# Spread the gated products over the picks, open with four products, and project values and outputs in half-precision parts

**Profiler page.** How to read it: one execution, slowest core, us unless ns; L and a number is a source line. 1 busy time by engine, 2 the same in 40 slices (tenths; PEclk the granted TensorE clock), 3 DMA queues, 4 the chain that set the end, 5 groups by cost and what they waited for, 6 DMA issues and landing times.

```text
span 1488.7 us, 29120 instructions
## 1 busy us (share of the span) xinstructions
PE 1349.9 (91%) x11024; PEld 740.0 (50%) x11024; DVE 1085.1 (73%) x2746; ACT 840.4 (56%) x1266; POOL 533.7 (36%) x638
## 2 busy tenths in 40 slices
PE   5687999999998999989999999989999899999697
PEld 3322565536654465535755356543654357553364
DVE  6993679857797578966789577975789667985534
ACT  5407773396635865287733966358752776339221
POOL 3203532254223542245322553235322453225143
PEclk8657999999999999999999999999999999999799
DMA  6001031200221021210222003211112102220031
GB/s 235 15 15 16 15 91 61 51 30 23 80 70 36 25 65 57 66 31 15 87 64 51 16 23 93 64 37 30 61 56 71 31 16 72 64 52 16 16 111 60
DMA packets 52207, 77.74 MB, mean 52 GB/s; under 512 B 6322, under 2 KB 26724, under 8 KB 51812
## 3 DMA queue, kind: packets, MB, share of 16 engines
q1 hardware_dynamic: 52068, 75.89, 17.5%
HBM read 66.95 MB, written 8.65 MB: 51 GB/s over the span
## 4 chain that ended last, share of the span: by engine, by line
PE 54%; DVE 22%; ACT 12%; issue 4%; DVEq 3%; POOL 2%; DMA 2%; SPq 0%; POOLq 0%
PE PS L568 12%; PE PS L556 12%; DVE CM L1346 8%; ACT UQ L986 7%; PE PS L712 7%; PE PS L486 4%; DVE hr L1156 3%; PE PS L503 3%; PE PS L456 3%; ACT UK L986 2%; POOL hp L1045 2%; PE PS L767 2%; PE PS L722 2%; PE PS L407 2%; DVEq L1148 1%
## 5 line engine op out<-in xcount | busy, mean ns | idle before, releaser
L1045 POOL TENSOR_TENSOR hp<-hr,hp 128x512 f16<-128x512 f32 (+1 forms) x200 | 236.9, 1184 | 623.6 <-ACT hp L843 560.3
L1346 DVE TENSOR_REDUCE CM<-PS 128x32 f32<-128x1024 f32 x320 | 377.3, 1219 | 29.3 <-PE PS L486 25.2
L568 PE MATMUL PS<-W,hp 128*128 128x256 f16 (+1 forms) x2400 | 315.1, 274 | 16.2 <-POOL hp L1045 15.7
L556 PE MATMUL PS<-x1T,W 128*128 128x512 f16 (+1 forms) x1200 | 314.2, 389 | 0.0
L568 PEld LDWEIGHTS PS<-W,hp 128*128 128x128 f16 (+1 forms) x2400 | 214.2, 98 | 104.0 <-POOL hp L1045 38.2
L843 ACT ACTIVATE hp<-hr 128x512 f16<-128x512 f32 (+1 forms) x178 | 112.7, 633 | 247.2 <-DVE hr L1156 229.7
L834 ACT ACTIVATE hr<-PS,CF 128x512 f32<-128x512 f32 (+1 forms) x200 | 137.0, 685 | 198.3 <-PE PS L556 193.0
L1156 DVE TENSOR_TENSOR hr<-hr,gB 128x512 f32<-128x512 f32 x176 | 126.1, 717 | 103.0 <-ACT hr L834 99.7
L556 PEld LDWEIGHTS PS<-x1T,W 128*128 128x128 f16 (+1 forms) x1200 | 108.7, 100 | 115.0 <-issue 38.7
L986 ACT ACTIVATE UK<-PS 128x1024 f32<-128x1024 f32 x160 | 153.4, 1041 | 10.8 <-PE PS L503 10.5
L986 ACT ACTIVATE UQ<-PS 128x1024 f32<-128x1024 f32 x160 | 150.4, 1042 | 1.6
(11 more groups left out here) (149 smaller groups left out, 1803.4 us busy)
## 6 DMA issues: line engine op xcount, KB each, us to landing
gB<-gates SPq DMA_DIRECT2D x64, 256.0 KB, 3.2
gB<-gates SPq DMA_DIRECT2D x32, 224.0 KB, 2.9
gB<-gates SPq DMA_DIRECT2D x32, 192.0 KB, 2.9
gB<-gates SPq DMA_DIRECT2D x32, 160.0 KB, 2.5
xT<-in_xT SPq DMA_DIRECT2D x8, 512.0 KB, 5.5
qET<-rows SPq DMA_DIRECT2D x16, 256.0 KB, 5.4
v<-in_x SPq DMA_DIRECT2D x8, 512.0 KB, 4.1
gB<-gates SPq DMA_DIRECT2D x32, 128.0 KB, 2.9
```

The source lines that it names most:

```text
L556: mm = pe.matmul(PS[0:w, BK_H[c % 2], :], W1[:, a, k, bass.ds(f0, w)], x1T[:, e, k, :], start=(n == 0), stop=(n == 5))
L568: mm = pe.matmul(PS[:, BK_Y + j // 2, (j % 2) * D:(j % 2 + 1) * D], hp[0:w, slot, a, j * P:(j + 1) * P], W2[0:w, e, bass.ds(c, 1), :].rear ...
L1045: nc.gpsimd.tensor_tensor(hp[0:w, slot, 1, :], hr[0:w, slot, :], hp[0:w, slot, 0, :], ALU.subtract).then_inc(pool_hp, 1)
L1346: nc.vector.tensor_reduce(dst, src, AX.X, ALU.max).then_inc(dve_cm, 1)
```

**Timings so far.**

- time, median of 3: 1489.6 us
- the profiled execution's own time: 1490.47 us
- its span: 1488.7 us
- TensorE busy: 1349.9 us (91%)
- VectorE busy: 1085.1 us (73%)
- ScalarE busy: 840.4 us (56%)
- GpSimd busy: 533.7 us (36%)
- chain that ended last, by engine: PE 54%, DVE 22%, ACT 12%, issue 4%, DVEq 3%

**Task.**

```python
# attention: 32 heads of 8, chunks of 32 keys
q, k = rope(x @ Wq.T), rope(x @ Wk.T);  v = x @ Wv.T
gate = einsum('bshd,bnhd->bhsn', q, kmean)         # mean key of each chunk
gate = where(future, -1e30, where(own_chunk, 1e30, gate))
sel = any(one_hot(top_k(gate, 4)))                 # the picks
p = softmax(where(sel & causal, q @ k.T / sqrt(8), -1e30))
o = p @ v
o = o * rsqrt(mean(o*o) + 1e-6) * o_norm_weight * sigmoid(x @ Wg1.T @ Wg2.T)
x = layernorm(x + o @ Wo.T)
# experts: 2 shared and 16 routed of width 176, 4 of 16 per token
out = x + sum_shared(relu(x @ w1 + b1) @ w2 + b2)
scores = sigmoid(x @ centroids.T) + bias;  gating = top 4 of scores, normed
out += sum_e gating[:, e] * (relu(x @ w1[e] + b1[e]) @ w2[e] + b2[e])
x = layernorm(x + out)
```

**Modification.** The values' and the output projection are made from half-precision high and low parts, three products for each single-precision one, with weights scaled by 64. ScalarE makes the high part of the next input beside two chunks of the reduction stage, GpSimd the low part; for the output projection ScalarE copies the heads to the high part and VectorE subtracts. The gates and the biases' rows are doubled in the partitions (98 rows in place of 34), so that four products replace eight. In the picks a gated product stands after both halves of `best`, after `select(j, 0)` and after `select(j, 1)`, and what is left of chunks 3 to 10 comes behind the last pick. At the start the products for queries and keys come before those for the values.

```diff
         xT = sb("xT", [P, KT, S])
+        xTp = sb("xTp", [P, 2, KT, S], F16)
...
-        aT = qf[:, 0:1024].rearrange("p (k s) -> p k s", k=KT)
+        aTp = qf[:, 0:1024].bitcast(F16).rearrange("p (e k s) -> p e k s", e=2, k=KT)
...
+        wide_w = kz[:, :, :].rearrange("p a s -> p (a s)").bitcast(F32)[:, 12 * D:16 * D].rearrange("p (n k d) -> p n k d", n=2, k=KT)
+        WVp = WA[:, :, 2 * D:3 * D].bitcast(F16).rearrange("p k (e d) -> p e k d", e=2)
+        WOp = WO[:, :, :].bitcast(F16).rearrange("p k (e d) -> p e k d", e=2)
...
-        gsp = sb("gsp", [P, NT, GP], F16)
+        gsp = sb("gsp", [P, NT, 2, 64], F16)
...
             def project_v(b, j):
 
                 if j == 0:
-                    pe.wait_ge(s_xT, 16 * b + 16)
-                for k in range(KT):
-                    mm = pe.matmul(PS[:, BK_Y + j // 2, (j % 2) * D:(j % 2 + 1) * D], xT[:, k, j * P:(j + 1) * P],
-                                   WA[:, k, 2 * D:3 * D], start=(k == 0), stop=(k == KT - 1))
+                    pe.wait_ge(act_xh, b * KT + KT)
+                    pe.wait_ge(pool_xl, b * KT + KT)
+                for n, (k, a, e) in enumerate((k, a, e) for k in range(KT) for a, e in ((0, 0), (0, 1), (1, 0))):
+                    mm = pe.matmul(PS[:, BK_Y + j // 2, (j % 2) * D:(j % 2 + 1) * D], xTp[:, a, k, j * P:(j + 1) * P],
+                                   WVp[:, e, k, :], start=(n == 0), stop=(n == 3 * KT - 1))
                 if j % 2:
                     mm.then_inc(pe_v, 1)
...
             def project(b, first, last):
                 for j in range(first, last):
+                    project_qk(b, j)
+                pe.wait_ge(dve_wide, 2)
+                for j in range(first, last):
                     project_v(b, j)
-                    project_qk(b, j)
...
-                    mm = pe.transpose(PSH[0:GP, BK_Y + 1, j * P:(j + 1) * P], gsp[:, j, :], identh)
+                    mm = pe.transpose(PSH[0:GT, BK_Y + 1, j * P:(j + 1) * P],
+                                      gsp[:, j].rearrange("p e c -> p (e c)")[:, 0:GT], identh)
...
-                    for e in range(2):
-                        pe.matmul(PS[:, BK_Y + j // 2, (j % 2) * D:(j % 2 + 1) * D], gTp[:, j * P:(j + 1) * P], B2[:, e, :],
-                                  start=(j % 2 == 0 and e == 0), stop=False, skip_group_check=True)
+                    pe.matmul(PS[:, BK_Y + j // 2, (j % 2) * D:(j % 2 + 1) * D], gTp[:, j * P:(j + 1) * P], B2,
+                              start=(j % 2 == 0), stop=False, skip_group_check=True)
...
-                        pe.wait_ge(act_aT, b * KT + k)
+                        pe.wait_ge(dve_aT, b * KT + k)
...
                 def project_out(k):
                     pe.wait_ge(act_aT, b * KT + k + 1)
                     pe.wait_ge(dve_otok, (b + 1) * NG + 1)
-                    for j in range(NT):
-                        mm = pe.matmul(PS[:, 4 + j // 2, (j % 2) * D:(j % 2 + 1) * D], aT[:, k, j * P:(j + 1) * P],
-                                       WO[:, k, :], start=(k == 0 and j % 2 == 0), stop=(k == KT - 1), skip_group_check=True)
-                        if j % 2 and k == KT - 1:
-                            mm.then_inc(pe_att, 1)
+                    for a, parts in ((0, (0, 1)), (1, (0,))):
+                        if a:
+                            pe.wait_ge(dve_aT, b * KT + k + 1)
+                        for j in range(NT):
+                            for e in parts:
+                                mm = pe.matmul(PS[:, 4 + j // 2, (j % 2) * D:(j % 2 + 1) * D], aTp[:, a, k, j * P:(j + 1) * P],
+                                               WOp[:, e, k, :], start=(k == 0 and a == 0 and j % 2 == 0 and e == 0),
+                                               stop=(k == KT - 1 and a == 1), skip_group_check=True)
+                            if j % 2 and k == KT - 1 and a == 1:
+                                mm.then_inc(pe_att, 1)
 
...
+            def high_x(b, k):
+                act.wait_ge(s_xT, 16 * b + 16)
+                nc.scalar.activation(xTp[:, 0, k, :], xT[:, k, :], ACT.Copy).then_inc(act_xh, 1)
+
+            for k in range(KT):
+                high_x(0, k)
+            act.wait_ge(dve_wide, 1)
+            nc.scalar.activation(WVp[:, 0], wide_w[:, 0], ACT.Copy).then_inc(act_wide, 1)
...
-                                     ACT.Copy).then_inc(act_v, 1)
+                                     ACT.Copy, scale=1.0 / WIDE).then_inc(act_v, 1)
...
                         if m is not None:
                             high(m, c, (C_MAX[0] + u) % 2)
+                        if more and u in (5, 6):
+                            high_x(b + 1, u - 5)
...
-                    nc.scalar.activation(aT[:, k, :], PS[:, BK_AT, :], ACT.Copy).then_inc(act_aT, 1)
+                    nc.scalar.activation(aTp[:, 0, k, :], PS[:, BK_AT, :], ACT.Copy).then_inc(act_aT, 1)
...
+            def low_x(b, k):
+                pool.wait_ge(act_xh, b * KT + k + 1)
+                nc.gpsimd.tensor_tensor(xTp[:, 1, k, :], xT[:, k, :], xTp[:, 0, k, :], ALU.subtract).then_inc(pool_xl, 1)
+
+            for k in range(KT):
+                low_x(0, k)
...
-                    for (first, last), steps in ((C_TOPK, NG // 2), (C_MAX, MAX_STEPS)):
-                        n = (last - first) // steps
-                        pool.drain()
-                        for i in range(0, steps):
-                            for u in range(n):
-                                low(m, i * n + first + u, (first + u) % 2)
+                    pool.drain()
+                    for c in range(*C_TOPK):
+                        low(m, c, c % 2)
+                    pool.drain()
+                for u, c in enumerate(range(*C_MAX)):
+                    if m is not None:
+                        low(m, c, c % 2)
+                    if more and u in (5, 6):
+                        low_x(b + 1, u - 5)
+                if m is not None:
...
+            nc.vector.tensor_scalar(wide_w[:, 0], WA[:, :, 2 * D:3 * D], WIDE, None, ALU.mult).then_inc(dve_wide, 1)
+            dve.wait_ge(act_wide, 1)
+            nc.vector.tensor_tensor(WVp[:, 1], wide_w[:, 0], WVp[:, 0], ALU.subtract).then_inc(dve_wide, 1)
...
-                link(nc.vector.tensor_copy(gsp[:, :, 0:NE], gat[:, :, :]))
-                nc.vector.tensor_tensor(gsp[:, :, NE:2 * NE], gat[:, :, :], gsp[:, :, 0:NE], ALU.subtract).then_inc(dve_g, 1)
+                twice = gat[:, :, :].unsqueeze(2).to_broadcast([P, NT, 2, NE])
+                link(nc.vector.tensor_copy(gsp[:, :, :, 0:NE], twice))
+                nc.vector.tensor_tensor(gsp[:, :, :, NE:2 * NE], twice, gsp[:, :, :, 0:NE], ALU.subtract).then_inc(dve_g, 1)
...
                 best(b, 1, 3, 1)
                 select(1, 0)
                 select(1, 1)
+
                 gate_next()
                 for j, bank in ((2, 0), (3, 1)):
                     best(b, j, bank, 0)
-                    gate_next()
                     best(b, j, bank, 1)
                     gate_next()
                     select(j, 0)
                     gate_next()
                     select(j, 1)
+                    gate_next()
+                for _ in range(*C_TOPK):
                     gate_next()
 
                 settled_wait(dve, pe_gate, (b + 1) * 3 + 1)
@@ -1399,15 +1452,22 @@
                 for i in range(0, NG // 2 - 1):
                     two_groups(i, False)
...
                 two_groups(NG // 2 - 1, True)
+                def heads_low(k):
+                    dve.wait_ge(act_aT, b * KT + k + 1)
+                    nc.vector.tensor_tensor(aTp[:, 1, k, :], PS[:, BK_AT, :], aTp[:, 0, k, :], ALU.subtract).then_inc(dve_aT, 1)
+
+                heads_low(0)
                 if more:
                     rope(b + 1, 0, 2)
+                heads_low(1)
                 if m is not None:
...
-                    nc.vector.tensor_tensor(x1n[:, 2 * i:2 * i + 2, :].rearrange("p t d -> p (t d)"), PS[:, 4 + i, :],
-                                            x[:, 2 * i:2 * i + 2, :].rearrange("p t d -> p (t d)"), ALU.add).then_inc(dve_x1, 1)
+                    nc.vector.scalar_tensor_tensor(out=x1n[:, 2 * i:2 * i + 2, :].rearrange("p t d -> p (t d)"), in0=PS[:, 4 + i, :],
+                                                   scalar=1.0 / WIDE, in1=x[:, 2 * i:2 * i + 2, :].rearrange("p t d -> p (t d)"),
+                                                   op0=ALU.mult, op1=ALU.add).then_inc(dve_x1, 1)
...
+            dve.wait_ge(s_small, 16 * N_SMALL)
+            nc.vector.tensor_scalar(wide_w[:, 1], WO[:, :, :], onw, WIDE, ALU.mult, ALU.mult).then_inc(dve_wide, 1)
...
```

More of the change, by code:

```diff
@@ L51 @@
 UNIT = 2.0 ** 15
+WIDE = 64.0
 OFF = 2.0 ** 15
@@ L110 @@
 GP = 2 * NE + NS
+GT = 64 + GP
 def build(nc, xT_d, x_d, wa_d, wg2_d, wo_d, w1_d, w2_d, cent_d, b2_d, cf_d, ch_d, cg_d, out_d, gates_d, rows_d):
@@ L183, in build @@
         gsum = sb("gsum", [P, NT])
-        gsp = sb("gsp", [P, NT, GP], F16)
+        gsp = sb("gsp", [P, NT, 2, 64], F16)
```

(40 more changed lines are left out.)

**Estimate beforehand.** TensorE was taken to bound the turn, except the reduction stage, and VectorE's work to set the picks' stage length; 0.45 + 0.49 + 3 - 0.3 = 3.6 us, seven times 25 us, less 1.5 to 2 us at the start: 1466 us, range 1455 to 1480 us.

**After the run.** The edit hardly moved the run time (-0.43%).

The kernel after takes 1485.29 us (median of eight runs, 1482.50 to 1487.92 us); the kernel before took 1491.97 us in its eight. The ratio is 0.9957, with a 95% interval of 0.9944 to 0.9970: 6.7 us faster, where some 24 us were forecast (1489.6 to 1466 us). The profiled execution took 1485.13 us, its span is 1483.2 us.

What follows compares the result with a forecast made beforehand.

Steps and rivals of the forecast that it cites:

- The direction: Whole kernel: faster, with a chance of 0.93; same 0.03, slower 0.04.
- The picks: Stack stage: new order ends picks before the last gated product; first reduction at about 574, not 577.59; 3 us per turn.
- TensorE's readiness: Before the first reduction: TensorE had its first products ready at about 572.5, though the reduction started at 577.59 us.
- The 0.3 us that the prediction booked for chunks disturbed by the new parts of the input: Per turn: a loss of 0.3 us for disturbed chunks, subtracted from the gains.
- its slower case: About 1494 us if TensorE waited for hidden chunks, or added copies and subtractions delayed the reduction stage's chunks; slower: 0.04.
- The opening products: Turn's opening, on the chain: eight passes of 0.98 us become four, 0.49 us less per turn.
- The projections: Values' and output projection: each saves 1 us of products per turn, but only 0.45 us in all counts.
- the first tile of the values: Values' projection: only the first block stands alone on the chain; its 1.06 us become 0.7 us.
- The 0.1 us for the output projection: Turn's end: 0.1 us gained; VectorE's new subtraction of some 0.7 us hides behind the eight first products.
- The start: Kernel's start: more conversions ahead of VectorE's chain give 1.5 us to 2 us back.

**Why the prediction was wrong.**

The kernel was forecast at 1466 us (1455 to 1480 us), 25 us gained in seven turns less 1.5 us to 2 us at the start; it came out at 1485.3 us, 6.7 us faster (ratio 0.9957, 0.9944 to 0.9970). The direction was right, the size about three and a half times too large.

**Main cause of the measured outcome.** The order of the gated products in the picks gives the gain, the four opening products add to it, and the half-precision parts of the two projections together take most of it back. With the new order alone the kernel took 1481.99 us, against 1491.39 us before it in the same series (ratio 0.9939). With the order and the four opening products it took 1475.59 us (0.9892). With the parts of both projections added, and the start's order of products with them, which is the change, it is 1485.29 us (0.9957). Everything but the order is 4.6 us slower than before (1495.95 us, ratio 1.0027).

**The picks: mechanism right, size wrong.** The prediction said that VectorE's last pick kept the first reduction back, that the new order would end the picks before the last gated product, that TensorE had its products for the first reduction ready at about 572.5 us, and that 3 of the 3.7 us to 577.59 us would be kept. The failed step is TensorE's readiness. About 572.3 us is only the end of its products up for a chunk; in program order the stacks of the last keys and queries and twelve products down follow. Its first products for a reduction ran at 574.65 us, after work without a gap. What the late picks really cost was its wait of 1.68 us before the products of the third reduction (578.87 us). From the first stacked keys to the first reduction the way fell from 29.7 us to 28.0 us, the reductions got 0.3 us longer (56.0 to 56.3 us), and the term is 1.4 us instead of 3 us: for seven turns 10 us instead of 21 us. The new order alone gained 9.4 us. The 0.3 us that the prediction booked for chunks disturbed by the new parts of the input are there with the order alone too, so they come from the order. The chunks did not hold TensorE up, as the prediction feared for its slower case: its products down waited 17.2 us for GpSimd's low parts in the whole kernel, 15.7 us before.

**The opening products: right, and counted low.** Eight instructions of 0.98 us became four of 0.44 us. From the additions at a turn's end to the next turn's stacks the shortest way fell from 23.8 us to 23.1 us, so the 0.49 us that was counted was if anything small. Added to the new order, the four products took the kernel from 1481.99 to 1475.59 us, 6.4 us where 3.4 us were counted for seven turns.

**The projections: the sign was wrong.** The prediction counted 0.45 us per turn for them, most of it for the first tile of the values, read from the chain of waits. The first tile's products did get shorter (0.83 us for 1.06 us on the chain), but the next product of TensorE waited for a copy on VectorE from 508.60 to 509.29 us and started at 509.35 us. Its counterpart before began at 509.28 us, in a turn whose exponentials ended 0.15 us earlier, so that less than 0.1 us of the 0.36 us counted was gained. The 0.1 us for the output projection, with the subtractions hidden behind the products, was wrong as well. VectorE's in-order queue puts the first half's low part (517.95 us) behind the last group's norm, and TensorE's transposes of the second half wait 0.95 us for it; the second half's low part (520.74 us) stands behind the rotation. Only the last four products, which need that low part, complete the sums, so the first addition waits for them until 522.02 us. The additions start 13.1 us after the last exponential, in place of 12.7 us, though the products themselves got 1.1 us shorter (2.85 us for 3.91 us). The Trainium skill, "PSUM — Partial Sum Buffer", section "Engine vs sequencer instructions", states that the queues of ScalarE, VectorE and GpSimd are strict FIFO; the trace agrees, since the heads of the first half were copied from 512.90 us on, and their low part came five microseconds later. With the output projection in single precision again the additions end 0.2 us to 0.5 us earlier, as before.

**The start: counted high.** The prediction gave 1.5 us to 2 us for more conversions at the start. The first stacked keys came at 49.0 us in place of 48.0 us, and the first turn was as long as before (151.2 us).

**What the prediction left out: the clock.** It counted no change of TensorE's clock. In the profiled run of the change some 34 us between 140 and 1370 us were granted at 1.2 GHz, in eight places; before, 17 us in five. The shortest turns last 171.35 us with the parts of both projections and 171.16 us without either, so by work and waits alone the parts gain nothing. Six turns took 1040.2 us with them and 1032.5 us without. Of these 7.7 us, 5.9 us lie in the score stages and the openings, the stages that hold the half clock, and 1.7 us between the last exponential and the end of the additions, which is the work and the waits of the output projection's parts. Ahead of the first stacked keys the conversions cost 2 us (49.0 us for 47.0 us), of which 1 us is won back in the first turn, and the last stretch, from the eighth turn's stacks to the end, is 1 us longer (242.8 us for 241.8 us). It takes both projections: with the parts of the values alone the kernel took 1475.55 us, with those of the output projection alone 1476.94 us, with neither 1475.59 us. The granted clock averaged over all runs goes the same way: 0.952 over eight runs of the change and 0.950 over ten runs of the change without its order, against 0.956 to 0.958 for the kernel before and for each of the four that lack the parts of one projection or both; with TensorE's idle time filled it is 0.955.

The clock is not shown to be all of it. Runs with about the same mean clock still differ: the change took 1482.94 us at 0.954 and 1482.87 us at 0.955, while the kernel with the output projection's parts alone took 1476.37 us and 1477.67 us at these clocks, the one with the values' parts alone 1476.21 us at 0.955, and the one with neither 1478.10 us at 0.952. The mean says nothing of where the half clock fell, and how the rest of the difference comes about is open.

Why both together lower the clock stays open too. The rows show what the engine did around the falls. In the score stages it was busy 5.44 of 7 us, but the kernel before was just as busy from 471 to 478 us and kept the full clock, so this does not set a fall apart. In the turns' openings it was busy without a break (7.00 of 7 us), soon after the end of the turn; there the change had left it idle for 0.95 us and 1.98 us, where the kernel before had 1.1 us in one wait behind the layernorm. Yet both kernels had four falls in openings. What the change had more of were four falls in score stages, where the kernel before had none, and the length of one of the openings' falls (10 us for 3.4 us); and with the new order alone, without any parts, there were three falls in score stages. These counts are of one profiled execution each. The Trainium skill, "TensorE: Matmul & The Clock Gate", section "Part 1: The HAM clock gate", says that "the default state is throttled, and activity releases the throttle". Over long stretches the trace agrees with it: in the first 145 us of the change TensorE was busy for 97 us and the mean clock was 0.71, from 140 to 1370 us it was busy for 1158 of 1230 us and the clock was 0.99. In the openings the trace shows TensorE active without a gap as the clock falls, and there the measurement goes its own way. When the idle times at the turn's end were filled with repeated products, the half clock in the middle went back to 17 us, but the kernel took 1484.86 us, since its first turn and its last stretch became 2.7 us and 2.8 us longer, 5.0 of these 5.5 us where no product was repeated. That is no proof either way.

**What to carry to other kernels.**

A wait that one engine's late work seems to cause is worth no more than the time until the other side could have started: follow that engine's own queue to the instruction in question before the difference is booked. Cheaper products on TensorE gain nothing where the next thing on it waits for another engine; three half-precision products with two conversions in place of one single-precision product did not shorten a turn here (171.35 us with them, 171.16 us without). Where a change has several parts, each wants its own run: here one part alone was better than the whole, and two parts that were harmless one by one cost 9.7 us together. And where a difference goes with the granted clock, runs at the same clock show whether the clock is all of it.

**What was not expected.**

Two kernels whose shortest turns differ by only 0.2 us (171.35 us with the parts of both projections, 171.16 us without) differ by 9.7 us in time. One of them is granted half clock for longer, and in the profiled executions some 6 us lie in the stages where that happened. Two things go with it. The long stretch at 1218 us, which cost 4.1 us in one opening (27.2 us for 23.1 us), stood in the same opening, the one before the eighth turn's stacks, in the profiled executions of the change and of the change without its order; it was in none of those of the kernels with fewer parts, and short where TensorE's idle time was filled. And taking 13 us of busy time from TensorE was no gain by itself: a kernel without the parts kept it busy 1343.7 us and was 9.7 us faster than one that kept it busy 1336.6 us.
